# Two tiles at a time on TensorE: scores of a pair, transposes of the pair before, then weighing and projections

## The chip, the core and the metric

The kernel runs on one core of a Trainium2 chip. The metric is the time of the device for one execution in microseconds. The time before is the median of three runs, 2567.99 us (2564.72 to 2577.13). One further execution was profiled, and every row below comes from it.

## The reference, cut to what matters

Sixteen graphs of 512 nodes with 384 features pass two layers of attention over an adjacency matrix, 12 heads of 32 features each. Both layers normalise, attend and add to their input:

```python
h = jnp.maximum(_layernorm(x, axis=-1), 0.0)
x = x + _L0_gnn_ref(h, adj, Wq, bq, Wk, bk, Wv, bv, beta)
h = jnp.maximum(_layernorm(x, axis=-1), 0.0)
x = x + _L1_gnn_ref(h, adj, adj, Wq, Wk, Wv, bv, Wo, bo)
```

The first layer's scores are q k / sqrt(32) + beta * adj where adj > 0 and -9e15 elsewhere. The second layer's are q k / sqrt(384) + 2 * adj; rows whose scores are all zero give zero, and its result is projected by Wo. In both layers a softmax over the 512 keys weighs the values.

## The kernel before

The layers run one after the other, with the intermediate result in device memory. In a layer the 16 graphs follow each other: two written out, a loop of six turns with two graphs each, two more written out. A graph has 48 steps. Step n is tile n: head n // 4, and 128 of the 512 query rows against all 512 keys. Heads come in three groups of four, because one 128-wide projection yields the queries or keys of four heads.

A tile passes four engines. TensorE makes its scores in one matmul from queries and keys split into a high and a low part and stacked (`s_ps`, two banks, line 909). VectorE adds the bias, takes the negated row minimum and writes `masked` (line 809, four slots). ScalarE writes the exponentials `probs` (line 622, four slots). TensorE transposes the tile in four 128x128 pieces to `t_ps` (two banks, line 926), two steps after its scores. Then ScalarE (line 610) or VectorE (line 791) copies it into `pt`: in the first layer ScalarE the even tiles, in the second all tiles but those with n % 3 == 2. ScalarE copies tile n-2 in its step n, ahead of exponential n; VectorE copies tile n-3 in its step n, ahead of masking n. In the second layer GpSimd also sums every masked tile (lines 499 and 504), and VectorE, seven steps behind a head's first tile, waits for that sum (line 782).

Sixteen tiles make a group of heads, which TensorE weighs with the values in four portions (`weigh`, line 880, one portion in each of the steps 19, 21, 23 and 25 after the group's first). A portion is four heads side by side, 32 output rows each.

Side work stands in a hand-written table, `side_tasks`: query and key projections (`qk`), values, the output projection (`project`), transposes of the next graph's normalised rows (`turn_h`), of the attention result (`turn_a`) and of a group's output (`turn_out`). Each entry names its steps and how many of its nine matmuls (line 825) stand in which step. ScalarE takes a finished task one step after its last matmul (`upper_part`: the high part), ahead of that step's copy and exponential; VectorE two steps after it (`lower_part`: the low part). In steps 21 to 27 ScalarE also normalises the next graph's rows (line 541), and in steps 24 to 30 it takes their transposes (line 548).

Each engine runs its instructions in the order in which the program lists them, and semaphores tie them together. On TensorE a step has the order: score n, a weighing portion if one is due, transposes of tile n-2, side work. The score waits for the masking of tile n-2 (its bank of `s_ps`). The transposes wait for the tile's exponentials and for the copy of the tile two before (its bank of `t_ps`):

```python
wait(pe, masked_done, g.count(STEPS, n - 1))
...
pe.wait_ge(probs_done, of.count(STEPS, n + 1))
before = n - T_BANKS
```

The stacked operands of a group come by 12 DMAs on SP's queue (three for each head); the first score of a head waits for its three.

Of the kernel before, what the change touches and what calls it, by code (L numbers as in the profile page):

```python
# [34 lines left out]
P = 128  # L35
T = N // P
C = D // P
GH = P // HD
G = H // GH
STEPS = H * T  # L40
# [5 lines left out]
STACKS = 3  # L46
PT_SLOTS = 6
T_BANKS, M_BANKS = 2, 3
# [4 lines left out]
LAG_TURN = 2  # L53
# [54 lines left out]
def wait(eng, sem, value):  # L108

    if not isinstance(value, int) or value > 0:  # L110
        eng.wait_ge(sem, value)
# [60 lines left out]
def layer_pass(nc, layer, x_in, adj, w_in, b_in, beta, x_out):  # L172

    first = layer == 0
    side = side_tasks(layer)
    ahead = sum(kind == "qk" and off == 1 for _, kind, _, off, _ in side)

    stats_steps = (4, 5, 6, 7)
# [10 lines left out]
    by_act = ACT_COPIES[layer]  # L189

    def copies(act, n):

        return n // STEPS * len(tiles_of[act]) + sum(m < n % STEPS for m in tiles_of[act])

    tiles_of = {act: [n for n in range(STEPS) if by_act(n) == act] for act in (True, False)}

    ctx = ExitStack()
    with ctx:
        def sb(name, shape, dt=F32):
            return ctx.enter_context(nc.sbuf_tensor(f"{name}_{layer}", shape, dt))  # L200

        def psum(name, shape):
            return ctx.enter_context(nc.psum_tensor(f"{name}_{layer}", shape, F32))

        def sem(name):
            return ctx.enter_context(nc.semaphore(f"{name}_{layer}"))
# [9 lines left out]
        qk_stack = sb("qk_stack", [SPLIT_ROWS, 2, 2, GH, N], F32R)  # L216
# [3 lines left out]
        probs = sb("probs", [P, 4, N])  # L220
# [10 lines left out]
        ident = sb("ident", [P, P])  # L231
# [6 lines left out]
        else:  # L238
# [12 lines left out]
        s_ps, t_ps, m_ps = (psum(n, [P, b, N]) for n, b in (("s_ps", 2), ("t_ps", T_BANKS), ("m_ps", M_BANKS)))  # L251
# [8 lines left out]
        stacked = [[sem(f"stacked{s}{j}") for j in range(GH)] for s in range(2)]  # L260
        scores_done, masked_done, probs_done, turned = (
            sem(n) for n in ("scores_done", "masked_done", "probs_done", "turned"))
        act_copied, dve_copied, weighed = (sem(n) for n in ("act_copied", "dve_copied", "weighed"))
# [42 lines left out]
        def tile_of(step, graph, lag):  # L306

            n, g = step - lag, graph
            while n < 0:
                n, g = n + STEPS, g.prev()  # L310
            return (g, n) if n < STEPS and g.exists() else None

        def group_of(step, graph, lag):

            at = tile_of(step, graph, lag)
            if at and at[1] % GT == 0:
                return at[0], at[1] // GT
            return None
# [501 lines left out]
        def _(pe):  # L820
# [66 lines left out]
            def head(g):  # L887
# [6 lines left out]

                pe.wait_ge(w_split, len(names) + (1 if first else 0))

            def job(g, steps):
                for step in steps:
                    if g.exists():
                        n = step  # L900
                        u, t = n // T, n % T
                        grp, j = u // GH, u % GH
                        slot = g.group_slot(grp)
                        if t == 0:

                            pe.wait_ge(stacked[slot][j], g.group_count(grp, 16 * STACKS))

                        wait(pe, masked_done, g.count(STEPS, n - 1))
                        nc.tensor.matmul(s_ps[:, n % 2, :], qk_stack[:, slot, 0, j, t * P:(t + 1) * P],  # L909
                                         qk_stack[:, slot, 1, j, :], start=True, stop=True).then_inc(scores_done, 1)  # L910
                    for c, lag in enumerate(LAG_WEIGH):
                        at = group_of(step, g, lag)
                        if at:
                            weigh(*at, c)
                    at = tile_of(step, g, LAG_TURN)
                    if at:
                        of, n = at

                        pe.wait_ge(probs_done, of.count(STEPS, n + 1))
                        before = n - T_BANKS  # L920
                        if by_act(before % STEPS):
                            wait(pe, act_copied, of.count(len(tiles_of[True]), copies(True, before + 1)))
                        else:
                            wait(pe, dve_copied, of.count(len(tiles_of[False]), copies(False, before + 1)))
                        for c in range(T):
                            last = nc.tensor.transpose(t_ps[:, n % T_BANKS, c * P:(c + 1) * P],  # L926
                                                       probs[:, n % 4, c * P:(c + 1) * P], ident[:])
                        last.then_inc(turned, 1)
                    for kind, k, of, parts in tasks_at(step, g, None):
                        for part, at in enumerate(parts):  # L930
                            if at == step:
                                make(kind, k, of, part, len(parts))

            walk(pe, head, job)


# [28 lines left out]
```

## Time and profile before

| | |
|---|---|
| median of the runs | 2567.99 us |
| the profiled execution | 2573.06 us |
| its span, first to last instruction | 2571.2 us |
| granted clock of TensorE, mean | 0.979 |
| TensorE busy | 2380.3 us, 93% |
| VectorE busy | 1922.2 us, 75% |
| ScalarE busy | 1988.1 us, 77% |
| GpSimd busy | 1564.1 us, 61% |

The first layer takes about the first 1240 us, the second the rest. Times in the rows count from the first instruction. Matmuls on TensorE overlap: a record's length holds its way through the array, so start to start tells what one costs. PE is TensorE, PEld its weight loads, ACT ScalarE, DVE VectorE, POOL GpSimd, SP the engine whose queue issues the DMAs.

### The profile page before, as it was taken

Reading aid. Unit: us, or ns where it says so; the run is one execution under the profiler, and the core shown is the slowest. Engines: PE = TensorE matmul, PEld = TensorE weight load, DVE = VectorE, ACT = ScalarE, POOL = GpSimd, SP = SyncE. Lnnn points to the kernel's source line nnn. Section 1 sums busy time; section 2 is a strip of 40 time slices with the busy share of each in tenths; the row PEclk is TensorE's granted clock in tenths of the full one; section 3 lists DMA queues with packets and bytes.
Section 4 is the critical chain, followed back from the end, with each engine's and each line's share of the span. In section 5 each row is a group of like instructions: output and inputs, shape, how many; then the busy total and the mean of one; then the engine's idle time right before and its main releaser. Section 6 shows DMA issues by size and latency. Waiting matters only on the chain.

```text
span 2571.2 us, 59402 instructions
## 1 busy us (share of the span) xinstructions
PE 2380.3 (93%) x15168; PEld 1689.9 (66%) x15168; DVE 1922.2 (75%) x4968; ACT 1988.1 (77%) x4648; POOL 1564.1 (61%) x2014
## 2 busy tenths in 40 slices
PE   6999999898998989999599999999999999999998
PEld 5666666665666666666366776766767667676775
DVE  5887777686776778777377777777777777777776
ACT  5888878687887878888378877887778777778775
POOL 6233343333343423341289888898888888888886
PEclk9999999998999999999799999999999999999999
DMA  5443434343434344332532434234342344433422
GB/s 150 103 125 106 102 102 128 104 104 104 99 104 125 107 104 128 105 97 75 153 83 73 123 104 129 74 84 123 106 129 73 82 121 112 121 80 82 127 76 62
DMA packets 168918, 269.33 MB, mean 105 GB/s; under 512 B 26192, under 2 KB 78416, under 8 KB 168528
## 3 DMA queue, kind: packets, MB, share of 16 engines
q1 hardware_dynamic: 168528, 264.87, 39.3%
q8 instruction: 154, 2.52, 0.4%
q14 instruction: 236, 1.93, 0.2%
HBM read 88.61 MB, written 25.17 MB: 44 GB/s over the span
## 4 chain that ended last, share of the span: by engine, by line
PE 31%; POOL 10%; issue 5%; ACT 3%; DVE 2%; POOLq 0%; SPq 0%; DVEq 0%; DMA 0%; ACTq 0%
PE m_ps L825 11%; PE t_ps L926 9%; PE o_ps L880 5%; POOL halves L504 5%; PE s_ps L909 4%; POOL halves L499 4%; ACT probs L622 1%; POOL x L481 1%; DVE masked L809 1%; DVE pt L791 1%; PE m_ps L863 0%; ACT ht_hi L548 0%; SPq L376 0%; PE m_ps L836 0%; PE m_ps L841 0%
## 5 line engine op out<-in xcount | busy, mean ns | idle before, releaser
L809 DVE CUSTOM_DVE_ANT_0 masked<-s_ps,bias 128x512 f32<-128x512 f32 x1536 | 1048.7, 686 | 318.5 <-PE s_ps L909 274.6
L622 ACT ACTIVATE probs<-masked,neg_max 128x512 f32<-128x512 f32 x1536 | 1106.7, 721 | 204.9 <-DVE neg_max L809 183.0
L926 PEld LDWEIGHTS t_ps<-ident,probs 128*128 128x128 f32 x6144 | 719.1, 141 | 596.2 <-ACT probs L622 255.6
L926 PE MATMUL t_ps<-ident,probs 128*128 128x128 f32 x6144 | 967.5, 280 | 106.7 <-ACT probs L622 74.8
L610 ACT ACTIVATE pt<-t_ps 128x512 f32<-128x512 f32 x896 | 533.3, 595 | 281.1 <-PE t_ps L926 232.5
L909 PE MATMUL s_ps<-qk_stack 96*128 96x512 f32 x1536 | 671.2, 437 | 41.3 <-issue 24.3
L499 POOL TENSOR_TENSOR halves<-masked 128x256 f32<-128x256 f32 x768 | 547.0, 734 | 133.3 <-DVE neg_max L809 87.4
L504 POOL TENSOR_TENSOR halves<-halves 128x512 f32<-128x512 f32 (+2 forms) x576 | 476.1, 827 | 45.2
L791 DVE COPY pt<-t_ps 128x512 f32<-128x512 f32 x640 | 438.5, 685 | 69.3 <-PE t_ps L926 51.9
L880 PE MATMUL o_ps<-pt,v_sb 128*32 128x512 f32 x3072 | 411.3, 609 | 1.7 <-issue 1.7
L490 POOL TENSOR_TENSOR x<-x,update 128x512 f32<-128x512 f32 x48 | 61.3, 1277 | 561.1 <-DVE update L760 561.1
L909 PEld LDWEIGHTS s_ps<-qk_stack 96*128 96x128 f32 x1536 | 293.2, 191 | 68.5 <-issue 31.9
L622 ACT ACTIVATION_READ_ACCUMULATOR probs<-masked,neg_max 128x1 f32 x1536 | 293.8, 191 | 0.0
L880 PEld LDWEIGHTS o_ps<-pt,v_sb 128*32 128x32 f32 x3072 | 62.3, 108 | 130.3 <-issue 119.7
L825 PE MATMUL m_ps<-wv_hi,ht_hi 128*128 128x384 f32 x384 | 140.2, 365 | 0.0
L825 PE MATMUL m_ps<-wv_hi,ht_lo 128*128 128x384 f32 x384 | 137.7, 359 | 0.0
L470 POOL TENSOR_TENSOR scaled<-bias,beta_col 128x512 f32<-128x512 f32 x64 | 66.7, 1042 | 113.2 <-DMA bias<-in_adj_dram 112.9
L825 PE MATMUL m_ps<-ht_hi,wq_hi 128*128 128x512 f32 x288 | 132.8, 461 | 2.5 <-DVE ht_lo L653 2.5
L825 PE MATMUL m_ps<-wv_lo,ht_hi 128*128 128x384 f32 x384 | 135.0, 352 | 0.0
L481 POOL TENSOR_TENSOR x<-x,row_bias 128x384 f32<-128x384 f32 x128 | 127.4, 1013 | 11.8 <-DMA x<-in_x_dram 11.6
L825 PE MATMUL m_ps<-ht_hi,wk_hi 128*128 128x512 f32 x288 | 132.2, 459 | 0.0
L472 POOL TENSOR_SCALAR hole<-bias 128x512 f32<-128x512 f32 x64 | 124.3, 1942 | 5.4
(76 smaller groups left out, 2916.4 us busy)
## 6 DMA issues: line engine op xcount, KB each, us to landing
qk_stack<-qk_parts SPq DMA_DIRECT2D x1152, 128.0 KB, 2.4
bias<-in_adj_dram SPq DMA_DIRECT2D x32, 1024.0 KB, 7.6
x_next<-in_x_dram SPq DMA_DIRECT2D x64, 192.0 KB, 3.1
x<-in_x_dram SPq DMA_DIRECT2D x64, 192.0 KB, 2.8
between_dram<-x SPq DMA_DIRECT2D x64, 192.0 KB, 1.9
x_next<-between_dram SPq DMA_DIRECT2D x64, 192.0 KB, 2.5
x<-between_dram SPq DMA_DIRECT2D x64, 192.0 KB, 2.9
out_dram<-x SPq DMA_DIRECT2D x64, 192.0 KB, 2.8
```

The costliest lines, as they stand in the source:

```text
L472: nc.gpsimd.tensor_scalar(hole[:], tile, 0.0, MASKED, ALU.is_le, ALU.mult).then_inc(bias_steps, 1)
L481: nc.gpsimd.tensor_tensor(x_sb[:, t], x_sb[:, t], row_bias[:], ALU.add).then_inc(biased, 1)
L499: nc.gpsimd.tensor_tensor(halves[:, u % 2, t, :], masked[:, n % 4, 0:N // 2], masked[:, n % 4, N // 2:N], ALU.add).then_inc(halved, 1)
L504: nc.gpsimd.tensor_tensor(halves[:, u % 2, :, 0:w], halves[:, u % 2, :, 0:w], halves[:, u % 2, :, w:2 * w], ALU.add).then_inc(folded, 1)
L610: nc.scalar.activation(pt[:, u % PT_SLOTS, :, t * P:(t + 1) * P], t_ps[:, n % T_BANKS, :].rearrange("p (c q) -> p c q", c=T), ACT.Copy).th ...
L622: nc.scalar.activation(probs[:, n % 4, :], masked[:, n % 4, :], ACT.Exp, bias=neg_max[:, g.slot(), u, t:t + 1], scale=-1.0, accum_out=sums ...
L791: nc.vector.tensor_copy(pt[:, u % PT_SLOTS, :, t * P:(t + 1) * P], t_ps[:, n % T_BANKS, :].rearrange("p (c q) -> p c q", c=T)).then_inc(dv ...
L809: nc.vector.tensor_tensor_reduce(out=masked[:, n % 4, :], in0=s_ps[:, n % 2, :], in1=bias[:, g.slot(), t, :], scale=negate, scalar=BIG, op ...
L825: last = nc.tensor.matmul(out, *terms[n], start=n == 0, stop=n == len(terms) - 1)
L880: last = nc.tensor.matmul(o_ps[j * HD:(j + 1) * HD, :], v_sb[:, c, u * HD:(u + 1) * HD], pt[:, u % PT_SLOTS, c, :], start=c == 0, stop=c = ...
L909: nc.tensor.matmul(s_ps[:, n % 2, :], qk_stack[:, slot, 0, j, t * P:(t + 1) * P], qk_stack[:, slot, 1, j, :], start=True, stop=True).then_ ...
L926: last = nc.tensor.transpose(t_ps[:, n % T_BANKS, c * P:(c + 1) * P], probs[:, n % 4, c * P:(c + 1) * P], ident[:])
```

## The change

Only the order of TensorE's instructions changes. The code of a score and of a tile's transposes moves into two functions, `score` and `turn`, with the same waits. In an even step n TensorE now lists the scores of n and n+1, then the transposes of n-2 and n-1; odd steps list neither. Weighing portions and side work stay in their steps, behind them. All other engines keep their order.

```diff
+            def score(g, n):
...
+            def turn(g, n):
...
             def job(g, steps):
                 for step in steps:
-                    if g.exists():
-                        n = step
...
+                    if step % 2 == 0:
+                        if g.exists():
+                            score(g, step)
+                            score(g, step + 1)
+                        for lag in (LAG_TURN, LAG_TURN - 1):
+                            at = tile_of(step, g, lag)
+                            if at:
+                                turn(*at)
                     for c, lag in enumerate(LAG_WEIGH):
                         at = group_of(step, g, lag)
                         if at:
                             weigh(*at, c)
-                    at = tile_of(step, g, LAG_TURN)
-                    if at:
-                        of, n = at
...
                     for kind, k, of, parts in tasks_at(step, g, None):
```

## Rows read from the trace of the kernel before

**Rows 1.** Busy time per engine, first layer: stretch, length, PE, PEld, DVE, ACT, POOL, clock.

```profile
864.00:896.00 32.00, 32.00 (x212) 22.83 (x210) 24.60 (x64) 26.41 (x61) 16.60 (x21) 1.00 0.46 132
897.50:910.20 12.70, 11.12 (x79) 7.36 (x77) 10.96 (x28) 12.62 (x30) 2.44 (x2) 1.00 0.55 125
911.00:928.00 17.00, 17.00 (x110) 10.74 (x109) 12.81 (x33) 13.89 (x32) 5.00 (x4) 1.00 0.18 40
```

**Rows 2.** The same table, two stretches of a graph in the second layer.

```profile
1786.50:1800.60 14.10, 11.82 (x83) 8.28 (x83) 10.70 (x28) 13.93 (x35) 13.06 (x17) 1.00 0.49 113
1801.00:1832.00 31.00, 31.00 (x195) 23.29 (x196) 23.06 (x62) 22.99 (x56) 26.09 (x36) 1.00 0.36 97
```

**Rows 3.** Waits, whole run: waiter, what for, us in total, times, longest.

```profile
POOL halves L499 <- DVE neg_max L809: 87.4, 87, 26.4
PE t_ps L926 <- ACT probs L622: 74.8, 122, 1.0
DVE qk_parts L661 <- issue: 36.2, 5, 8.4
```

**Rows 4.** Timeline of PE, second layer: start, length, line, operation; steps 18 to 20.

```profile
1778.90 0.40 PE L909 MATMUL s_ps<-qk_stack 96*128 96x512 f32 x1
1779.14 0.60 PE L926 MATMUL t_ps<-ident,probs 128*128 128x128 f32 x4
...
1780.53 0.48 PE L909 MATMUL s_ps<-qk_stack 96*128 96x512 f32 x1
1780.94 1.06 PE L880 MATMUL o_ps<-pt,v_sb 128*32 128x512 f32 x8
1781.94 0.65 PE L926 MATMUL t_ps<-ident,probs 128*128 128x128 f32 x4
1782.35 0.48 PE L909 MATMUL s_ps<-qk_stack 96*128 96x512 f32 x1
```

**Rows 5.** Timeline of ACT, the same graph, exponentials 21 to 23 and 29.

```profile
1787.58 0.71 ACT L622 ACTIVATE probs<-masked,neg_max 128x512 f32<-128x512 f32 x1
...
1788.28 0.71 ACT L622 ACTIVATE probs<-masked,neg_max 128x512 f32<-128x512 f32 x1
...
1788.99 0.58 ACT L567 ACTIVATE qk_parts<-m_ps 128x512 fp32r<-128x512 f32 x1
...
1790.71 0.60 ACT L610 ACTIVATE pt<-t_ps 128x512 f32<-128x512 f32 x1 [0.17 <-PE t_ps L926]
1791.21 0.71 ACT L622 ACTIVATE probs<-masked,neg_max 128x512 f32<-128x512 f32 x1
...
1801.53 0.72 ACT L622 ACTIVATE probs<-masked,neg_max 128x512 f32<-128x512 f32 x1 [0.86 <-DVE neg_max L809]
```

**Rows 6.** Timeline of PE, the same graph: side work of steps 22 and 30.

```profile
1787.13 0.48 PE L825 MATMUL m_ps<-ht_lo,wk_hi 128*128 128x512 f32 x1
...
1788.14 0.39 PE L825 MATMUL m_ps<-ht_hi,wk_lo 128*128 128x512 f32 x1
...
1801.36 0.42 PE L825 MATMUL m_ps<-wo_hi,at_hi 128*128 128x384 f32 x1
```

**Rows 7.** Timeline of ACT, first layer: exponentials 30 and 31.

```profile
909.62 0.72 ACT L622 ACTIVATE probs<-masked,neg_max 128x512 f32<-128x512 f32 x1
...
911.07 0.72 ACT L622 ACTIVATE probs<-masked,neg_max 128x512 f32<-128x512 f32 x1 [0.64 <-DVE neg_max L809]
```

**Rows 8.** Timeline of PE, the same graph: transposes 30, first projection of step 32.

```profile
910.56 0.65 PE L926 MATMUL t_ps<-ident,probs 128*128 128x128 f32 x4 [0.75 <-ACT probs L622]
910.97 0.48 PE L825 MATMUL m_ps<-ht_hi,wq_hi 128*128 128x512 f32 x1
```

**Rows 9.** Timeline of PE behind the first layer's jump back: transposes 47, projections, score.

```profile
941.07 1.09 PE L926 MATMUL t_ps<-ident,probs 128*128 128x128 f32 x4 [3.61 <-DVE pt L791]
941.81 0.78 PE L825 MATMUL m_ps<-ht_hi,wk_hi 128*128 128x512 f32 x1
...
943.24 0.63 PE L909 MATMUL s_ps<-qk_stack 96*128 96x512 f32 x1
```

More of the change, by code:

```diff
@@ L895, in head @@
                 pe.wait_ge(w_split, len(names) + (1 if first else 0))
+            def score(g, n):
+                u, t = n // T, n % T
+                grp, j = u // GH, u % GH
+                slot = g.group_slot(grp)
+                if t == 0:
+                    pe.wait_ge(stacked[slot][j], g.group_count(grp, 16 * STACKS))
+                wait(pe, masked_done, g.count(STEPS, n - 1))
+                nc.tensor.matmul(s_ps[:, n % 2, :], qk_stack[:, slot, 0, j, t * P:(t + 1) * P],
+                                 qk_stack[:, slot, 1, j, :], start=True, stop=True).then_inc(scores_done, 1)
+            def turn(g, n):
+                pe.wait_ge(probs_done, g.count(STEPS, n + 1))
+                before = n - T_BANKS
+                if by_act(before % STEPS):
+                    wait(pe, act_copied, g.count(len(tiles_of[True]), copies(True, before + 1)))
+                else:
+                    wait(pe, dve_copied, g.count(len(tiles_of[False]), copies(False, before + 1)))
+                for c in range(T):
+                    last = nc.tensor.transpose(t_ps[:, n % T_BANKS, c * P:(c + 1) * P],
+                                               probs[:, n % 4, c * P:(c + 1) * P], ident[:])
+                last.then_inc(turned, 1)
             def job(g, steps):
                 for step in steps:
-                    if g.exists():
-                        n = step
[L901 to L910, printed above, removed]
+                    if step % 2 == 0:
[6 more added lines that the diff above has]
+                                turn(*at)
                     for c, lag in enumerate(LAG_WEIGH):
@@ L914, in job @@
                             weigh(*at, c)
-                    at = tile_of(step, g, LAG_TURN)
-                    if at:
-                        of, n = at
[L919 to L928, printed above, removed]
                     for kind, k, of, parts in tasks_at(step, g, None):
```

## The prediction

> **What bounds the kernel now.** I read the page's busy shares first (TensorE leads, in the table above), then tables of busy time over stretches of one graph, then the waits, then the timelines of single engines. A busy share alone is not the whole truth, because matmuls overlap, so the stretches decide. In the first layer TensorE is busy without a break from 864 to 896 us and from 911 to 928 us, while in 897.5 to 910.2 us it has 11.12 of 12.70 us and ScalarE has 12.62 of 12.70 [rows 1]. The second layer repeats it: TensorE 31.00 of 31.00 us in one stretch, ScalarE 13.93 of 14.10 in the one before [rows 2]. So a graph is a long stretch in which TensorE sets the pace, and a short one (steps 22 to 31, in which the transposes of the next graph's normalised rows load ScalarE) in which ScalarE does. In both kinds the engine that sets the pace has almost no idle time. That leaves little to win: the order on TensorE can only give back its idle time, and its two largest entries are 74.8 us in which transposes wait for probabilities and, behind the loop's jump back, waits that VectorE's restart causes [rows 3].
>
> The reader needs four prices. A score takes 0.24 us until the transposes behind it start, four transposes 0.41 us, four transposes and a score 0.65. A weighing step (eight matmul records) takes 1.00 us to the next group [rows 4]. From the start of an exponential to the start of the transposes that waited for it: 909.62 to 910.56, 0.94 us [rows 7, 8]. Two exponentials in a row start 0.70 us apart [rows 5].
>
> **The change, part by part.** Nothing is added or removed: the same scores, transposes, weighings and projections, the same waits, each once. Per pair of steps, before: score n, (weigh), transposes n-2, projections n, score n+1, (weigh), transposes n-1, projections n+1. After: score n, score n+1, transposes n-2, transposes n-1, projections n, (weigh), projections n+1. No DMA moves, and SP's and GpSimd's orders stay.
>
> *Grouping itself.* Where TensorE sets the pace, score to transposes takes 0.24 us, which is the score's own length, so there is no cost of switching to save: 0. Score to score is not in this trace; its nearest row is that 0.24, and I take it as equal. A weighing follows a score now and will follow a projection; behind it will mostly stand a score where transposes stand now. Its border to the score ahead is 0.41 us where a score to transposes is 0.24 [rows 4], so up to 0.17 us of a border depends on what the neighbours are, though part of it is a recorded start that runs early. 384 weighings by between -0.1 and +0.1 us (my estimate from that difference) are -38 to +38 us; I take 0, since the neighbours on both sides stay full-width matmuls.
>
> *Score n+1 ahead of transposes n-2.* Transposes n-2, and the copy on ScalarE behind them, come 0.24 us later in the pair. That costs nothing while TensorE sets the pace; at the entry into ScalarE's stretch it moves ScalarE's whole chain by 0.24 us, once per graph in the first layer.
>
> *Transposes n-1 ahead of projections n.* This is the costly edit. Until now projections n ran while exponential n-1 was still under way; now they are queued behind transposes that wait for it. Behind those projections wait ScalarE's and VectorE's halves of their results.
> Entry into ScalarE's stretch, second layer: exponential 21 (counted from the graph's first) starts at 1787.58, and the five projection matmuls of step 22 start at 1787.13, the last at 1788.14 with 0.39 us; ScalarE takes their result at 1788.99 with no idle time [rows 5, 6]. After the change transposes 21 start at 1787.58 + 0.94 = 1788.52, the projections at 1788.93, the last ends 1.40 us later at 1790.33, and ScalarE takes them 1.36 us later than now. From there to exponential 23 the row has 2.22 us, 0.17 of which is a wait for transposes 21 that is then over. So exponential 23 comes 1.36 - 0.17 = 1.2 us later, and ScalarE, full for the next 13 us, cannot make it up: 1.2 us per graph.
> Exit from the stretch: projections 30 start at 1801.36, and exponential 29 at 1801.53 [rows 5, 6]. After: transposes 29 at 1802.47, projections at 1802.88, 1.52 us later; of this, score 31 and transposes 29 (0.65) are work done earlier in exchange. Loss 0.87 us. First layer, in the same way: exponential 31 at 911.07, transposes 912.01, projections 912.42 against 910.97 [rows 7, 8], 1.45 - 0.65 = 0.80 us.
> In the TensorE stretches I take 0: the odd step's work covers ScalarE's half of an even step's task, since its 0.58 us [rows 5] stands against a weighing of 1.00 in nearly all such pairs. Where the cover is short I estimate 0.2 us for some three pairs a graph: 32 graphs x 3 x 0.2 = 19 us as upper bound.
>
> *The loop's jump back, first layer.* VectorE restarts late (36.2 us in 5 waits [rows 3]); TensorE has done the three projections of step 0 by then and stands at transposes 47. After the change these projections are behind transposes 47. At that place the matmuls are slow: three take 941.81 to 943.24 = 1.43 us [rows 9]. 5 x 1.43 = 7 us.
>
> *Gain.* Score n+1 earlier means an earlier masked tile n+1, for which GpSimd waits 87.4 us in the run, 26.4 of it in one wait at the start [rows 3]; the rest is some 4 us a graph of the second layer. Most of it is slack of TensorE's stretch. Bounds 0 and -0.7 us a graph (one tile's addition, my estimate); I take -0.4: -6 us.
>
> **Sum.** Second layer 16 x (1.2 + 0.87) = 33, first layer 16 x (0.24 + 0.80) = 17, jumps 7, gain -6: +51 us. The profiled execution has 2573.1 us (span 2571.2 and 1.9 around it), 5 us over the median of 2568.0; 2573 + 51 = 2624, and against the median of the runs 2568 + 51 = 2619 us, 2.0% slower.
>
> **Rivals.**
> (1) Nothing to measure: the transposes' wait is swallowed. TensorE has 12.70 - 11.12 = 1.6 us of idle time in ScalarE's stretch [rows 1], and a shift that falls into them is free. Against it: entry and exit are just the places where the other engine takes over with no idle time. Then only the jumps stay: 2568 + 7 = 2575.
> (2) Faster: the weighing's border gets cheap. In favour: 0.17 us that the border after a score has over the plain one. Against: the same kind of load stands before it. It decides from 51 / 384 = 0.13 us per weighing on; at 0.2 us, 384 x 0.2 = 77 us are won, and 2568 + 51 - 77 = 2542 results.
> (3) Much slower: transposes n-1 wait in every pair, not at the stretches' ends alone. Two exponentials are 0.70 us apart, transposes n-2 take 0.41: 0.29 x 768 pairs = 223 us, 2568 + 7 + 223 = 2798. Against: in TensorE's stretches ScalarE has 5.6 us idle in 32 [rows 1], so exponential n-1 is done in time there.
> (4) The clock falls where eight transposes stand in a row. In ScalarE's stretch, mostly transposes and scores, the granted clock is 1.00, the 2.4 GHz level [rows 1], and at the slow place behind the jump four transposes take 1.09 us, against 0.65 [rows 8, 9]; the engine had stood 3.61 us there. If four pairs a graph ran so, 32 x 8 x 0.44 = 113 us would be added: 2732. The Trainium skill (TensorE: Matmul & The Clock Gate, Part 4: PE-mode transpose) says that transposes do not count as activity for the clock as matmuls do, by which longer runs of them would be a risk; the row with 1.00 speaks against it here, so it gets little.
>
> **How the numbers follow.** Within 0.5% (2555 to 2581 us) is about what a measurement of this kernel cannot tell from no change. Forecast (1 to 4% slower) 0.60; rival 1 0.19; rival 2 0.13; rival 3 0.05; rival 4 0.03. Of rival 1 some 0.02 is over 0.5%. Faster 0.13, same 0.17, slower 0.70. The forecast's own range is 2585 to 2675 (51 us less two thirds of the stretch terms, and with +38 and +19 on top). With rival 1 added the range reaches down to 2555; up to 2685.
>
> **What would show it.** In the profile after: transposes waiting for the exponentials well over 74.8 us, most of it at steps 22 to 32, none in the long stretches; projections starting right behind transposes of the odd tile; ScalarE with about a microsecond idle ahead of its half of the projections of step 22 in the second layer; a score right behind a score in about 0.23 us; weighings of 1.00 us as now. The prediction is wrong if weighings get shorter, if the wait does not grow, or if waits appear in every pair.

## The result and the profile after

The changed kernel takes 2663.7 us (median of 4 runs, 2655.6 to 2665.5) against 2567.1 us before: 1.0363 times as long, with a 95% interval of 1.0338 to 1.0388. That is 97 us slower. The forecast was 51 us slower, so its sign and its range held and its size did not. The profiled execution after took 2655.6 us, the lower end of its runs, and the one before 2573.1 us; the profiles therefore hold 83 us of the difference (2653.8 - 2571.2), and it is these 83 us that can be traced.

The page of the kernel after, its busy times:

```profile
span 2653.8 us, 59366 instructions
PE 2420.6 (91%) x15168; PEld 1719.2 (65%) x15168; DVE 1889.8 (71%) x4968; ACT 1974.1 (74%) x4648; POOL 1566.5 (59%) x2014
```

TensorE runs the same 15168 matmuls as before, and the granted clock is 0.979 as before. Its busy time is 40 us longer with the same work, so it is no measure of the loss here: records overlap, and one that nothing follows closely counts at its whole length. The table over stretches starts at the same steps as [rows 1] and, in its last row, the second layer's ScalarE stretch of [rows 2], from 1.08 us ahead of exponential 21 to 0.93 us ahead of exponential 29 in both kernels:

```profile
893.90:925.90 32.00, 31.34 (x204) 23.22 (x203) 23.50 (x63) 23.93 (x58) 14.80 (x19) 1.00 0.45 131
929.30:942.00 12.70, 11.22 (x76) 7.19 (x74) 10.36 (x27) 12.65 (x31) 2.37 (x2) 1.00 0.54 124
944.25:961.25 17.00, 16.64 (x105) 10.19 (x104) 10.97 (x29) 12.07 (x29) 3.61 (x3) 1.00 0.17 38
1847.85:1863.52 15.67, 13.65 (x94) 8.73 (x92) 10.87 (x28) 14.10 (x35) 13.83 (x18) 1.00 0.45 103
```

TensorE's long stretches are no longer full (31.34 of 32.00 and 16.64 of 17.00, where both were full). ScalarE's short stretch is as full as before in the first layer (12.65 of 12.70, where it was 12.62), so what is lost there is lost at its ends. In the second layer the same tiles take 15.67 us where they took 14.10, with ScalarE busy for 14.10 of them: there it has gaps in the stretch itself.

The waits of the whole run, after, answer to [rows 3]:

```profile
POOL halves L499 <- DVE neg_max L809: 120.5, 148, 27.2
PE s_ps L906 <- DVE neg_max L809: 87.7, 92, 5.4
PE t_ps L918 <- DVE pt L791: 50.0, 80, 3.7
PE t_ps L918 <- ACT probs L622: 19.9, 48, 0.7
```

Two rows of the kernel before that belong beside them:

```profile
PE t_ps L926 <- DVE pt L791: 30.3, 31, 5.5
PE s_ps L909 <- DVE neg_max L809: 10.6, 3, 5.2
```

The wait that was to grow, transposes for exponentials, fell from 74.8 to 19.9 us. Two others took its place: scores that wait for masking (10.6 us in 3 waits before, 87.7 in 92 now) and transposes that wait for VectorE's copy of the tile whose bank they need (30.3 us in 31 waits before, 50.0 in 80 now). These three together grew by 42 us only, half of what was lost. A recorded wait is shorter than the loss: in the timeline below the transposes of tile 3 are recorded with 0.66 us idle, but start 1.27 us behind the transposes ahead of them instead of 0.41, a loss of 0.86. The transposes' record is 0.60 us long where the next group usually starts 0.41 behind it, so its last 0.2 us count as busy although nothing runs behind it. Waits say who waits for whom; how much is lost is better read from fixed points of the work.

Such points exist here. When the score of an even step starts, TensorE has done exactly the same work in both orders. The table below gives the time from one such score to the one four steps on, before, and the difference that each kernel shows, in us per graph, worked out from the starts of the scores, mean of the 12 graphs of the loop. Each column is one profiled execution. "Copies first", "interleaved" and the others are the experiments that follow.

| layer, steps | before | after | scores paired alone | copies first and paired | interleaved | three copies moved to ScalarE | copies first, not paired |
|---|---|---|---|---|---|---|---|
| first, 0 to 4 (5 of 12 behind the jump) | 9.63 | -0.35 | -0.54 | -0.72 | -0.14 | -0.82 | +0.64 |
| first, 4 to 8 | 6.57 | +0.94 | 0.00 | +0.07 | +0.89 | +0.26 | +0.04 |
| first, 8 to 20 | 18.08 | +0.08 | +0.05 | +0.07 | +0.13 | +0.11 | +0.02 |
| first, 20 to 28 | 11.43 | +0.26 | +0.10 | +0.16 | +0.23 | +0.26 | +0.37 |
| first, 28 to 36 | 12.30 | +0.76 | +0.62 | +0.76 | +0.67 | +0.76 | +0.04 |
| first, 36 to 44 | 12.38 | +0.99 | +0.03 | +0.16 | +0.97 | +0.61 | +0.01 |
| first, 44 to 48 | 5.21 | +0.19 | +0.04 | +0.09 | -0.08 | +0.24 | +0.28 |
| first, graph | 75.6 | +2.8 | +0.3 | +0.6 | +2.7 | +1.4 | +1.4 |
| second, 0 to 16 | 24.43 | +0.44 | +0.09 | +0.41 | +0.46 | +0.38 | -0.17 |
| second, 16 to 28 | 20.39 | +1.05 | +0.08 | +0.99 | +1.14 | +1.22 | -0.25 |
| second, 28 to 36 | 14.80 | +1.10 | +0.91 | +0.75 | +1.09 | +1.29 | -0.36 |
| second, 36 to 48 | 20.98 | -0.19 | -0.34 | -0.29 | -0.08 | -0.15 | +0.06 |
| second, graph | 80.6 | +2.4 | +0.8 | +1.9 | +2.6 | +2.7 | -0.7 |

The column of after, 16 graphs in each layer, gives 16 x (2.84 + 2.39) = 84 us, so the table accounts for the 83. 51 us of it stand where the prediction put them: the steps 20 to 36 of the first layer and 16 to 36 of the second. Nearly all the rest is in the steps 4 to 8 and 36 to 44 of the first layer, TensorE's own stretch, where the prediction had 0.

The first row hides one more place. Behind a jump back, steps 0 to 4 of the first layer take between 11.1 and 14.0 us before and between 9.9 and 12.6 us after, and in a control below that changes nothing at these steps 8.6 to 11.7: the jumps scatter by more than the change does to them. In the six graphs that are second in their turn of the loop, and so do not start behind a jump, the same steps take 7.44 us before and 8.01 after, 0.57 us more, with 7.45 for scores paired alone and 7.53 with copies first and paired. So the first layer loses time in its first pair too, and the jumps of this execution cover it.

What happens there is read from three timelines of one pair, steps 4 and 5 of a graph of the first layer (start, length, line, operation). TensorE, after:

```profile
897.09 0.40 PE L825 MATMUL m_ps<-ht_hi,wk_lo 128*128 128x512 f32 x1
897.41 1.06 PE L880 MATMUL o_ps<-pt,v_sb 128*32 128x512 f32 x8
898.41 0.73 PE L906 MATMUL s_ps<-qk_stack 96*128 96x512 f32 x2
898.98 0.60 PE L918 MATMUL t_ps<-ident,probs 128*128 128x128 f32 x4
900.25 0.63 PE L918 MATMUL t_ps<-ident,probs 128*128 128x128 f32 x4 [0.66 <-DVE pt L791]
```

ScalarE, after, the same microseconds:

```profile
897.58 0.68 ACT L564 ACTIVATE qk_parts<-m_ps,qk_bias 128x512 fp32r<-128x512 f32 x1
```

VectorE, after:

```profile
898.29 0.75 DVE L661 SCALAR_TENSOR_TENSOR qk_parts<-m_ps,qk_bias,qk_parts 128x512 fp32r<-128x512 f32 x1 [1.13 <-ACT qk_parts L564]
898.96 0.55 DVE L673 BATCH_NORM_STATS2 stat<-x_next 128x6 f32<-128x384 f32 x1
899.42 0.67 DVE L791 COPY pt<-t_ps 128x512 f32<-128x512 f32 x1
```

Read it from the top. The last projection of step 2 starts at 897.09. ScalarE takes the high part of its result at 897.58. VectorE has stood idle for 1.13 us for that and takes the low part at 898.29, then a statistic, and only at 899.42 the copy of tile 1, which has lain in its bank since the transposes of the pair before. Transposes of tile 3 need that bank and start at 900.25. Before the change they stood one step later, behind the projections of step 4, score 5 and a weighing. The same graph before, the transposes of the last tile of the graph ahead first, then step 4's place on TensorE and VectorE in order of time:

```profile
863.51 0.63 PE L926 MATMUL t_ps<-ident,probs 128*128 128x128 f32 x4 [0.68 <-DVE pt L791]
...
868.56 0.42 PE L825 MATMUL m_ps<-wv_hi,ht_hi 128*128 128x384 f32 x1
868.69 0.68 DVE L791 COPY pt<-t_ps 128x512 f32<-128x512 f32 x1
...
870.83 0.66 PE L926 MATMUL t_ps<-ident,probs 128*128 128x128 f32 x4
```

TensorE's 2.27 us from 868.56 to 870.83 covered the copy at 868.69 and all that stood ahead of it. The copy needs nothing of the low part; it only stands behind it on its engine. The pair of step 0 in this graph meets the same thing, with the copy behind a low part again. It waited for that copy before as well (863.51), but less:

```profile
893.42 0.63 PE L918 MATMUL t_ps<-ident,probs 128*128 128x128 f32 x4 [1.05 <-DVE pt L791]
```

In ScalarE's stretch the picture is close to the predicted one. ScalarE, after, second layer, exponentials 21, 23 and 29 as in [rows 5]:

```profile
1848.93 0.71 ACT L622 ACTIVATE probs<-masked,neg_max 128x512 f32<-128x512 f32 x1
...
1851.87 0.60 ACT L567 ACTIVATE qk_parts<-m_ps 128x512 fp32r<-128x512 f32 x1 [0.59 <-PE m_ps L825]
...
1853.81 0.73 ACT L622 ACTIVATE probs<-masked,neg_max 128x512 f32<-128x512 f32 x1
...
1864.45 0.72 ACT L622 ACTIVATE probs<-masked,neg_max 128x512 f32<-128x512 f32 x1 [1.18 <-DVE neg_max L809]
```

From exponential 21 to exponential 23 it was 1791.21 - 1787.58 = 3.63 us [rows 5] and is 1853.81 - 1848.93 = 4.88: 1.25 us more, where 1.2 was predicted. ScalarE takes the projections 2.94 us behind exponential 21 instead of 1.41, and stands idle for them. TensorE, after, at the stretch's end, where steps 28 to 31 stand:

```profile
1860.27 0.50 PE L906 MATMUL s_ps<-qk_stack 96*128 96x512 f32 x1 [1.14 <-DVE neg_max L809]
...
1864.47 0.50 PE L906 MATMUL s_ps<-qk_stack 96*128 96x512 f32 x1 [0.99 <-DVE neg_max L809]
...
1865.81 0.42 PE L825 MATMUL m_ps<-wo_hi,at_hi 128*128 128x384 f32 x1
```

The second score of a pair waits for the masking two tiles back, and everything behind it waits too, the projections at 1865.81 last. These projections start 1.36 us behind exponential 29 (1865.81 - 1864.45), where 1.35 had been worked out; before, they started 0.17 ahead of it.

### The profile page after: what moved, and what is told of

Its sections match the earlier page's. It is cut to its first block and busy times, and to the rows that moved or that the text cites. A ratio compares the mean times of both kernels' runs of the same rounds, so it can differ in the third digit from the quotient of the medians.

```text
span 2653.8 us, 59366 instructions
## 1 busy us (share of the span) xinstructions
PE 2420.6 (91%) x15168; PEld 1719.2 (65%) x15168; DVE 1889.8 (71%) x4968; ACT 1974.1 (74%) x4648; POOL 1566.5 (59%) x2014
## 5 line engine op out<-in xcount | busy, mean ns | idle before, releaser
L809 DVE CUSTOM_DVE_ANT_0 masked<-s_ps,bias 128x512 f32<-128x512 f32 x1536 | 1028.5, 685 | 415.3 <-PE s_ps L906 327.2
L918 PE MATMUL t_ps<-ident,probs 128*128 128x128 f32 x6144 | 855.6, 276 | 71.3 <-DVE pt L791 50.0
L906 PE MATMUL s_ps<-qk_stack 96*128 96x512 f32 x1536 | 568.9, 440 | 117.3 <-DVE neg_max L809 87.7
L499 POOL TENSOR_TENSOR halves<-masked 128x256 f32<-128x256 f32 x768 | 550.1, 734 | 169.8 <-DVE neg_max L809 120.5
L906 PEld LDWEIGHTS s_ps<-qk_stack 96*128 96x128 f32 x1536 | 260.9, 191 | 441.7 <-issue 223.8
L661 DVE SCALAR_TENSOR_TENSOR qk_parts<-m_ps,qk_bias,qk_parts 128x512 fp32r<-128x512 f32 x96 | 72.1, 751 | 149.1 <-ACT qk_parts L564 121.2
```

What stands on the lines that cost most here:

```text
L499: nc.gpsimd.tensor_tensor(halves[:, u % 2, t, :], masked[:, n % 4, 0:N // 2], masked[:, n % 4, N // 2:N], ALU.add).then_inc(halved, 1)
L661: nc.vector.scalar_tensor_tensor(out=qk_parts[:, 2 * which + 1, :], in0=m_ps[:, bank, :], scalar=qk_bias[:, which, grp:grp + 1], in1=qk_pa ...
L809: nc.vector.tensor_tensor_reduce(out=masked[:, n % 4, :], in0=s_ps[:, n % 2, :], in1=bias[:, g.slot(), t, :], scale=negate, scalar=BIG, op ...
```

## The experiments

Theory B is the prediction's: transposes n-1 ahead of projections n cost the time. Theory A, formed on the profile after: the earlier score n+1, or VectorE's copy late behind its other work, costs it. Each kernel is edited from the kernel after unless it says otherwise; ratios are to the kernel before.

**Scores paired, transposes not.** Each step keeps its own transposes, behind its weighing:

```diff
-                    if step % 2 == 0:
-                        if g.exists():
-                            score(g, step)
-                            score(g, step + 1)
-                        for lag in (LAG_TURN, LAG_TURN - 1):
+                    if step % 2 == 0 and g.exists():
+                        score(g, step)
+                        score(g, step + 1)
...
+                    at = tile_of(step, g, LAG_TURN)
+                    if at:
+                        turn(*at)
```

> Only the scores are paired: in an even step scores n and n+1, then in every step the weighing portion, the transposes of n-2 and the side work as in the kernel before. Theory A (the second score of a pair waits for VectorE's masking of tile n-1, and the second transposes for VectorE's copy): the waits of the second score stay, 2.4 us a graph in the first layer and 2.9 in the second in the changed kernel, in part in exchange for the waits for exponentials that the kernel before has at those steps (2.6 and 3.0 us a graph): some 25 us over before, 2590 us, with waits of scores for VectorE near 87.7 us; no waits for VectorE's copies beyond those of before. Theory B (as predicted: transposes n-1 ahead of projections n are what costs): only the entry term of 0.24 us a graph is left, 4 us, 2571 us.

Measured: 2586.4 us, 1.0059 (1.0040 to 1.0078), +17 us, nearer to theory A. Its waits:

```profile
PE s_ps L906 <- DVE neg_max L809: 95.1, 95, 5.3
PE t_ps L918 <- ACT probs L622: 17.6, 36, 0.7
PE t_ps L918 <- DVE pt L791: 14.8, 16, 4.3
```

This kernel has the large wait of the kernel after, scores for masking, even a little larger (95.1 us against 87.7), and loses only 17 us. So that wait is not the loss: in ScalarE's stretch TensorE has to wait for a tile somewhere, and the second score is merely the first to meet it; the interleaved kernel below bears that out. What this kernel does lose stands at the exits from ScalarE's stretch, some 24 us (16 x (0.62 + 0.91)), with some time won elsewhere. What the copies cost is absent here: steps 4 to 8 show no difference.

**Transposes paired, scores not.**

```diff
+                    if g.exists():
+                        score(g, step)
                     if step % 2 == 0:
-                        if g.exists():
-                            score(g, step)
-                            score(g, step + 1)
```

> Only the transposes are paired: every step has its own score; in an even step the transposes of n-2 and n-1 follow it, then weighing and side work. Theory A: the second transposes' wait for VectorE's copy of tile n-3 stays (1.6 us a graph in the first layer, 0.8 in the second), 16 x 2.4 = 38 us, and the dearer weighing border up to 18: 2605 to 2623 us. Theory B: nearly all of the loss is here, 2655 us or more, with transposes waiting for exponentials.

Measured: 2902.4 us, 1.1299 (1.1271 to 1.1327), +333 us. Theory A missed by far; theory B's "2655 us or more, with transposes waiting for exponentials" holds in words, with a loss several times the one meant. Transposes wait 201.7 us for exponentials, in 380 waits, and 103.8 us for VectorE's copies. ScalarE's timeline shows how (two exponentials, a pair of steps apart, neither held up by ScalarE itself):

```profile
872.83 0.72 ACT L622 ACTIVATE probs<-masked,neg_max 128x512 f32<-128x512 f32 x1 [1.34 <-DVE neg_max L809]
...
876.19 0.72 ACT L622 ACTIVATE probs<-masked,neg_max 128x512 f32<-128x512 f32 x1 [0.41 <-DVE neg_max L809]
```

Between the two, TensorE starts the transposes that waited for the first at 873.69 and, behind the projections, the next odd score at 874.89; its masking ends in time for 876.19. Score n+1 stands behind transposes n-1, these wait for exponential n-1, and that for score n-1: each such pair takes one whole round of score, masking, exponential and transposes. Here rival 3's wait exists, in half of the 768 pairs (380). The full change escapes it because it lists score n+1 ahead of the transposes. So the effects of the two halves are not to be added up, and this kernel says nothing about the copies.

**The copies first.** The kernel after, with VectorE's copy of tile n-3 at the head of its step instead of behind low part and statistics:

```diff
                 for step in steps:
+                    at = tile_of(step, g, LAG_DVE_COPY)
+                    if at and not by_act(at[1]):
+                        of, n = at
...
+                        dve.wait_ge(turned, of.count(STEPS, n + 1))
+                        free_slot(dve, of, u)
...
```

> The changed kernel, with VectorE's copy of tile n-3 moved to the head of its step, ahead of the low parts of finished side work. Theory A: the waits of the second transposes for that copy (50.0 us in the run, some 16 of them behind the loop's jump) mostly go, 16 x 2.4 = 38 us of them at most: 2626 us, and the waits of the second score remain. Theory B: VectorE's order does not matter, 2664 us.

Measured: 2610.1 us, 1.0150 (1.0123 to 1.0177), 54 us faster than the kernel after, more than the 38 that theory A gave as the most. The waits:

```profile
PE s_ps L906 <- DVE neg_max L809: 85.2, 93, 5.2
PE t_ps L918 <- ACT probs L622: 32.5, 73, 1.3
PE t_ps L918 <- DVE pt L771: 8.7, 5, 4.6
```

The wait for copies is gone but for 5 times, and with it the loss of the steps 4 to 8 and 36 to 44 (from +1.92 to +0.23 us a graph). The wait of scores for masking stays, and so do the losses in ScalarE's stretch. At the second layer's entry this kernel shows what the prediction described, TensorE and then ScalarE:

```profile
1810.88 0.65 PE L918 MATMUL t_ps<-ident,probs 128*128 128x128 f32 x4 [0.38 <-ACT probs L622]
1811.28 0.48 PE L825 MATMUL m_ps<-ht_lo,wk_hi 128*128 128x512 f32 x1
...
1809.94 0.71 ACT L622 ACTIVATE probs<-masked,neg_max 128x512 f32<-128x512 f32 x1
1812.72 0.60 ACT L567 ACTIVATE qk_parts<-m_ps 128x512 fp32r<-128x512 f32 x1 [1.16 <-PE m_ps L825]
1814.66 0.73 ACT L622 ACTIVATE probs<-masked,neg_max 128x512 f32<-128x512 f32 x1
```

Transposes 21 wait for exponential 21 (1809.94) and start 0.94 us behind it (0.93 in each of the twelve graphs of the loop), the projections 1.34 us behind it, and ScalarE stands idle for 1.16 us ahead of them; from exponential 21 to 23 it is 4.72 us, against 3.63 before. In the kernel after, TensorE came to this place later, held up by a copy at the pair before, and lost nearly the same (4.88).

**Two controls for that.** First the kernel before with the copies first, then scores paired alone with the copies first (the same edit of VectorE's order in both).

> The control of the copy experiment: the kernel before, with VectorE's copy of tile n-3 at the head of its step. Theory A (the copy is late only for transposes that stand a step earlier): nothing of the 53 us that the same move gave the changed kernel; at most the 9 us that the kernel before waits for copies at steps 27 and 30 of the second layer: 2558 to 2569 us. Rival: the move is a gain of its own, whatever the order on TensorE: 2515 us.

> Scores paired, transposes each in its own step, VectorE's copy at the head of its step. It differs from the changed kernel with copies first (2610 us) only in the transposes of n-1, which stand behind projections n and the weighing again. Theory A: scores paired alone cost 17 us and had few waits for copies, so 2580 to 2587 us; the 25 us or so that remain to 2610 are then what the prediction priced (transposes n-1 ahead of the projections) with the border of the weighing. Rival: copies first help this order by as much as the other (53 us): 2535 us.

Measured: 2583.3 us, 1.0046 (1.0028 to 1.0064), and 2602.5 us, 1.0136 (1.0105 to 1.0168). Both are slower than the same kernel without the edit, by 13 and 16 us, where a small gain or nothing was expected. The loss is in the first layer (steps 0 to 4, +0.64 us a graph in the first control, and there in the graphs that do not start behind a jump too, 8.22 us against 7.44). The copy now waits for its transposes at the head of VectorE's step, 51.9 us in all in the kernel before and 145.7 and 312.7 in the two controls:

```profile
DVE pt L771 <- PE t_ps L926: 145.7, 207, 5.2
DVE pt L771 <- PE t_ps L918: 312.7, 323, 5.9
```

With the transposes paired the same wait is 24.4 us, as the transposes come earlier. So the edit is no improvement in general; it helps the kernel after because of what the change did. That makes a square of four: pairing the transposes costs 2663.7 - 2586.4 = 77 us with the copies in their old place and 2610.1 - 2602.5 = 8 us with the copies first. The 8 is measured against a kernel that the copies first slow down; against scores paired alone, 2610.1 - 2586.4 = 24 us remain, so that 54 of the 77 go with the copies' order. Most of what the transposes' place costs, it costs by way of the copies' order. Not all layers alike, though: by graph, pairing the transposes costs the second layer 1.6 us with either order of the copies, the first layer 2.6 without and -1.1 with (nearly all of the -1.1 in steps 0 to 4, where the copies first hurt the kernel without paired transposes and the jumps scatter). In the second layer the copies are not the cause.

**Three copies by ScalarE.** The kernel after, the smallest edit that takes the copy's wait out of three pairs of the first layer:

```diff
-ACT_COPIES = (lambda n: n % 2 == 0, lambda n: n % 3 != 2)
+ACT_COPIES = (lambda n: n % 2 == 0 or n in (1, 33, 37), lambda n: n % 3 != 2)
```

> The changed kernel with the first layer's copies of tiles 1, 33 and 37 made by ScalarE instead of VectorE; nothing else moves. These are the copies for which the second transposes of the pairs 4, 36 and 40 wait (0.83, 0.45 and 0.32 us a graph). Theory A: 16 x 1.6 = 26 us less, 2638 us, and 1.5 us less if ScalarE is late with them. Theory B: 2664 us.

Measured: 2640.3 us, 1.0268 (1.0249 to 1.0286), 23 us faster than the kernel after, as expected.

```profile
PE t_ps L918 <- DVE pt L791: 21.3, 29, 1.6
```

Its profiled span is 15 us shorter than that of after, so between 15 and 23 us hang on three copies of a graph. The first layer's loss halves, from 2.8 to 1.4 us a graph, though 0.5 of that stands in steps 0 to 4, where the jumps scatter. The pair of step 0, whose copy was not moved, keeps its loss (8.19 us against 7.44 in the graphs without a jump).

**Both pairs interleaved.** Score n, transposes n-2, score n+1, transposes n-1, then the rest: the transposes n-1 stay ahead of the projections, but the second score comes no earlier than behind transposes n-2.

```diff
-                        if g.exists():
-                            score(g, step)
-                            score(g, step + 1)
-                        for lag in (LAG_TURN, LAG_TURN - 1):
+                        for k, lag in enumerate((LAG_TURN, LAG_TURN - 1)):
+                            if g.exists():
+                                score(g, step + k)
```

> The changed kernel with score n+1 behind the transposes of n-2: score n, transposes n-2, score n+1, transposes n-1, projections n, weighing, projections n+1. Theory A (a second score ahead costs 17 us by its wait for masking, and the second transposes' wait for VectorE's copy the most of the rest): the copies' waits stay, the score's wait now delays only transposes n-1: some 2645 us. Theory B (transposes n-1 ahead of projections n are what costs): 2664 us, no change. If the earlier score is what feeds ScalarE in time, as the run with paired transposes alone suggests (2902 us): 2700 us or more.

Measured: 2659.8 us, 1.0350 (1.0330 to 1.0370), the same as the kernel after, as theory B had it (theory A: 2645).

```profile
PE t_ps L918 <- ACT probs L622: 88.8, 169, 1.0
PE s_ps L906 <- DVE neg_max L809: 11.8, 6, 4.9
```

The score's wait for masking is back near its old size (11.8 us, 10.6 before) and the transposes' wait for exponentials at 88.8; the time is the same. The two are one wait under two names, met first by whichever instruction stands first. The second score's early place therefore costs nothing beside transposes n-1 ahead of the projections.

**The weighing's border.** The kernel before, with a step's weighing behind its transposes instead of ahead of them:

```diff
+                    at = tile_of(step, g, LAG_TURN)
+                    if at:
+                        turn(*at)
                     for c, lag in enumerate(LAG_WEIGH):
                         at = group_of(step, g, lag)
                         if at:
                             weigh(*at, c)
-                    at = tile_of(step, g, LAG_TURN)
...
```

> The kernel before with one change: a weighing portion stands behind the step's transposes instead of ahead of them, as in the changed kernel. If a portion's border costs 0.05 us more ahead of a score than ahead of transposes (the changed kernel's rows: 0.52 to the score behind, which then takes 0.33 to the next): 384 x 0.05 = 18 us, 2585 us. If the neighbours do not matter: 2567 us. Below it, down to 2555, if transposes that come 1 us earlier in these steps free ScalarE's copies earlier.

Measured: 2575.3 us, 1.0024 (1.0012 to 1.0037), +6 us, between the two values expected. That is 6 / 384 = 0.016 us for a weighing if all of it is put down to the border; the transposes also come a microsecond earlier here, and no run separates the two. Rival 2 needed 0.13 us of gain, and no gain came.

**Pairs that start at the odd step.** The edit is `step % 2 == 1`, with the scores of n and n+1 from there; scores 0 and 47 stand alone.

> The changed kernel with the pairs shifted by one step: score 0 alone, then in an odd step scores n and n+1 and the transposes of n-2 and n-1. The second transposes of a pair are then of an even tile, for which the tile three back is copied by ScalarE in the first layer. Theory A: the first layer's waits of second transposes for VectorE's copy (1.6 us a graph, and more behind them: copies first gave 2.3 us a graph there) go, the second scores' waits for masking stay: 2620 to 2640 us. Rival: a pair costs the same wherever it starts: 2664 us.

Measured: 2716.9 us, 1.0570 (1.0551 to 1.0589), +146 us; both expectations missed. The copies' wait shrinks, from 50.0 to 31.3 us, but transposes wait 102.7 us for exponentials where it was 19.9, in 161 waits. Why just these pairs suffer was read from the waits and not tested; it stays open.

**Whether ScalarE alone bounds its stretch.** The kernel before, with one copy of the first layer (tile 26) and two of the second (22, 25) given from ScalarE to VectorE:

> The kernel before with three copies a pair of graphs moved from ScalarE to VectorE in the stretch in which ScalarE sets the pace: tile 26 in the first layer, tiles 22 and 25 in the second. If that stretch is bound by ScalarE (as read before the change), 0.49 us a copy comes off it: 16 x 0.49 x 3 = 24 us less at most, 2545 us; half of it if VectorE is late then, 2557 us. If TensorE's order sets it, nothing: 2569 us.

Measured: 2569.1 us, 0.9991 (0.9978 to 1.0004): nothing in sum. ScalarE was relieved of about 0.6 us in the first layer's stretch and 1.2 us in the second's, and no time came back there: steps 20 to 28 of the first layer take 0.03 us more, steps 28 to 36 even 0.64 us more, and steps 16 to 36 of the second 0.14 more. What balances it, 1.27 us a graph in steps 0 to 4 of the first layer, is the scatter of the jumps, where this edit changes nothing. So taking load off ScalarE alone wins nothing there, against the prediction's reading that ScalarE sets the pace; but VectorE got that load, and whether it or a tile's whole chain over four engines sets the pace wasn't tested.

**A version of the order before.** TensorE's order of before; the copies first in the second layer only, where the control had shown a gain of 0.7 us a graph; and tile 26 of the first layer copied by VectorE.

> A version that is to beat both kernels: TensorE's order of before; VectorE's copies at the head of their step in the second layer alone (with copies first everywhere a graph of the second layer took 79.9 us against 80.6, one of the first 77.0 against 75.6), and tile 26 of the first layer copied by VectorE (75.2 against 75.6). If the layers' gains add: 16 x (0.7 + 0.4) = 18 us, 2552 us. If they were the two runs' own scatter: 2570 us.

Measured: 2565.0 us, 0.9975 (0.9964 to 0.9987), 4.6 us less than before, where 18 had been hoped for. The gain of tile 26 had been read from a graph's time with its jumps; its move costs 0.65 us a graph in steps 28 to 36 here too, 16 x 0.65 = 10 us, while the second layer wins 0.48. It is the fastest kernel of the study, by half of the 0.5% that the prediction called measurable, though its interval ends below 1.

## Why the prediction was right in sign and short in size

Term by term, in us of the whole run, from the table above (16 graphs a layer):

| step of the prediction | predicted | measured |
|---|---|---|
| first layer, entry into ScalarE's stretch (steps 20 to 28) | 4 | 16 x 0.26 = 4 |
| first layer, exit (28 to 36) | 13 | 16 x 0.76 = 12 |
| second layer, entry (16 to 28) | 19 | 16 x 1.05 = 17 |
| second layer, exit (28 to 36) | 14 | 16 x 1.10 = 18 |
| TensorE's stretches, first layer (4 to 8, 36 to 44) | 0, bound 19 | 16 x 1.92 = 31 |
| the jump back (44 to 48, 0 to 4) | 7 | 16 x -0.16 = -3, not to be told from scatter |
| weighing's border and the rest | 0 | 5 |
| gain for GpSimd | -6 | not seen |

**The sign** stands on the step "transposes n-1 ahead of projections n", and that step held. The interleaved kernel has the same time with the score in another place, and scores paired alone lose 17 us only. The four entry and exit terms sum to 50 us predicted and 51 measured, but not all of that is the mechanism that the prediction gave. At the second layer's entry it is: scores paired alone lose 0.08 us there, the orders with paired transposes 0.99 to 1.22. At the exits the step is enough (0.67 and 1.09 in the interleaved order), but not needed: scores paired alone lose 0.62 and 0.91 us there without it. And the first layer's entry was put down to score n+1 ahead of transposes n-2, which gives 0.10 us by itself, while the interleaved order has 0.23 without it: there the number agrees by luck. (The 1.36 us of the entry is 1.34 by its own figures, 1790.33 - 1788.99, which changes nothing.)

**The step that failed is "In the TensorE stretches I take 0".** Its reason was that the odd step's work covers ScalarE's half of an even step's task, 0.58 us against a weighing of 1.00. That counted one of four pieces. Behind ScalarE's half stand, on VectorE, the low part (0.67 us to the next start), a statistic (0.46) and the copy (0.67 us long, 0.83 to the transposes), and the transposes of the pair need that copy. The cover was compared with one engine's share of the chain instead of with the chain to the next instruction of TensorE. The bound of 19 us had the same fault: it took 0.2 us for three pairs a graph, and there are three such pairs in the first layer's steps 4 to 8 and 36 to 44, at some 0.6 us each (1.92 / 3), and a fourth at step 0 with 0.57. With the copies first 27 us of it go (16 x 1.70), and moving the three copies takes back 15 to 23 us.

**The jump back** is a term that the runs cannot size. The projections do stand behind transposes 47 now. But the five jumps of one execution differ by some 3 us among themselves, and steps 0 to 4 behind a jump take 12.72 us before, 10.77 after and 9.68 in the kernel of before with three copies given to VectorE, an edit that touches nothing there: a spread larger than the 1.43 us a jump that was predicted. What these steps do show is the pair of step 0, which waits longer for its copy (1.05 us against 0.68 in the graph shown) and was priced at nothing.

**The gain for GpSimd** didn't come: its wait for masked tiles grew from 87.4 to 120.5 us. That the tiles are earlier within a pair but the pairs longer is the likely reading.

**The sign to look for was wrong.** "If the wait does not grow" was to refute the forecast, and the wait of transposes for exponentials fell to 19.9 us while the forecast's terms in ScalarE's stretch came out. The prediction didn't follow its own new order one instruction further up: score n+1 stands ahead of those transposes and waits for the masking of tile n-1, which ends before exponential n-1 starts. TensorE meets the late tile there first. Also at the second layer's entry, projections start 1.50 us behind exponential 21 (1850.43 to 1848.93), 1.35 had been worked out, but no wait is recorded at transposes 21: TensorE came late itself, after 0.60 us for a copy at the pair before. With the copies first that wait is there, as shown above. And for the exit either half is enough: steps 28 to 36 of the second layer lose 0.91 us with the scores paired alone and 1.09 in the interleaved order, 1.10 with both.

**The other signs.** As said came a score 0.23 us behind a score (the pair behind plain projections starts at 920.49 and 920.72), and a weighing of 1.00 us (897.41 to 898.41). ScalarE stands idle ahead of the projections of step 22, but for 0.59 us where about one was expected.

**The rivals.** Nothing to measure (2575) fell: the exit's shift was not swallowed. Faster by the border (2542) fell: the border did not get cheaper, neither in the control nor in the changed kernel, where a score behind a weighing takes longer. A wait in every pair (2798) is not in the changed kernel, but the kernel with only the transposes paired has it in half of its pairs, at +333 us; the 0.29 us that were worked out for it per pair were too few, as 333 / 768 = 0.43 with its waits for copies in it. The clock (2732) fell: the granted clock is 1.00, the 2.4 GHz level, in all stretches shown, and eight transposes in a row take 0.80 us to the next group (895.74 to 896.54), twice the 0.41 of four. The Trainium skill (TensorE: Matmul & The Clock Gate, Part 4: PE-mode transpose) states that transposes don't count for the clock as matmuls do; this kernel doesn't decide that, as matmuls stand between its groups of eight and the clock stays at 1.00 in the stretches shown. Longer runs were not tried.

**What stays open:** the jumps, whose scatter is as large as several terms of the sum, with one profiled execution of each kernel; the second layer's 0.44 us in steps 0 to 16, 7 us in all, which paired transposes bring with either order of the copies; what the copy wait at pair 20 of the second layer costs by itself, as the wait for exponential 21 takes its place when it goes; and the 14 us between the difference of the medians and that of the two profiled executions.

## What to carry to other kernels

When an instruction is moved forward in one engine's queue, follow each of its waits back through the other engine's queue: what counts is not what it needs, but all that stands ahead of it there, and the cover must be longer than that whole sequence. Look which instruction of the new order meets the late data first, before saying which wait will grow. Compare two orders at points where the same work is done, because a wait can change its name at no cost (87.7 us here) while the real loss sits in a smaller row (50.0).

## What the runs showed of the hardware

A score that follows a weighing takes 0.34 us to the next score (median of 315 in the kernel after), where one that follows projections takes 0.24: the pair behind the weighing (898.41) has its transposes 0.57 us later (898.98), the pair at 920.49 at 920.96, 0.47. A score that follows transposes takes 0.32 us to the next transposes (449 in the kernel before), against 0.24 behind projections; so the order before had a border of that kind too, and the prediction's flat 0.24 left out both. A recorded idle time ahead of a matmul is about 0.2 us less than what was lost from start to start (0.66 against 0.86).
